# Expert tiles planned in the order in which their rows are complete, and each pair's outputs read back, summed on three engines and stored among the later tiles

**Profiler page.** One profiled execution on the slowest core, in us unless ns is written; L12 is line 12 of the kernel. 1 busy time (PEld: TensorE's weight loads), 2 busy tenths in 40 slices (PEclk: granted clock), 3 DMA queues, 4 the chain that ended last, 5 costly groups with the idle time before them and its releaser, 6 DMA issues.

```text
span 497.9 us, 13000 instructions
## 1 busy us (share of the span) xinstructions
PE 397.9 (80%) x4092; PEld 306.5 (62%) x4092; DVE 384.4 (77%) x1397; ACT 322.4 (65%) x651; POOL 245.0 (49%) x289
## 2 busy tenths in 40 slices
PE   1457599999999999999999976986999999993000
PEld 0235376677767776767677754675888899992000
DVE  1776788999999998999999875297566777662787
ACT  2345469888988888788888855884665666661000
POOL 2524334255755575556545543357756566666000
PEclk9997799999999999999999999799999999998555
DMA  8563534555575567557656536435545556522998
GB/s 241 151 161 94 148 116 136 155 172 157 169 227 164 176 207 214 156 165 220 198 153 214 162 117 175 131 94 153 176 157 171 151 168 181 171 99 84 332 383 296
DMA packets 74442, 87.09 MB, mean 175 GB/s; under 512 B 9437, under 2 KB 65226, under 8 KB 74250
## 3 DMA queue, kind: packets, MB, share of 16 engines
q1 hardware_dynamic: 66666, 67.39, 46.0%
q0 software_dynamic: 6816, 18.65, 10.2%
q10 hardware_dynamic: 896, 0.23, 0.2%
HBM read 51.07 MB, written 35.18 MB: 173 GB/s over the span
## 4 chain that ended last, share of the span: by engine, by line
PE 29%; DVE 25%; issue 13%; DMA 13%; ACT 8%; POOL 6%; SPq 5%; ACTq 1%; POOLq 0%; DVEq 0%
PE ps_J L970 7%; PE ps_F L970 6%; PE ps_S L970 5%; DMA y_got<-store_y 4%; DMA x_in<-in_x 4%; SPq L503 3%; PE ps_T L980 2%; PE ps_R L1147 2%; DVE lg L1425 2%; PE ps_S L1072 2%; POOL store_x L656 2%; ACT xn_B L740 2%; PE ps_O L1085 2%; SPq L490 1%; DVE xs L1491 1%
## 5 line engine op out<-in xcount | busy, mean ns | idle before, releaser
L662 POOL DMA_INDIRECT store_y<-y_out,y_row x78 | 78.0, 999 | 41.1 <-DVE y_out L1792 25.3
L656 POOL DMA_INDIRECT store_x<-xn_E,slot_u x64 | 65.3, 1020 | 27.7 <-issue 16.9
L796 ACT ACTIVATE prob<-ps_S 128x512 f32<-128x512 f32 x128 | 72.1, 592 | 4.7 <-PE ps_S L1072 4.6
L1780 DVE TENSOR_TENSOR h_lo<-h_f,h_hi 128x512 f16<-128x512 f32 x39 | 27.2, 698 | 33.0 <-ACT h_hi L857 33.0
L1072 PE MATMUL ps_S<-q_stack,k_stack 128*128 128x256 f16 x256 | 43.4, 284 | 4.4 <-issue 2.5
L1085 PE MATMUL ps_O<-prob,v_wide 128*32 128x128 f32 x1024 | 42.5, 285 | 0.3 <-ACT prob L796 0.3
L629 POOL TENSOR_TENSOR rstd_B<-var_B,minus_half 128x2 f32<-128x2 f32 x16 | 11.8, 734 | 56.7 <-DVE var_B L1351 56.7
L849 ACT ACTIVATE h_f<-ps_F,bin_t 128x256 f32<-128x256 f32 x56 | 23.5, 471 | 22.5 <-PE ps_F L970 22.5
L970 PE MATMUL ps_J<-wout_hi,h_hi 128*128 x112 | 30.6, 273 | 8.5 <-DVE y_out L1792 6.1
L1072 PEld LDWEIGHTS ps_S<-q_stack,k_stack 128*128 128x128 f16 x256 | 21.8, 100 | 22.1 <-ACT prob L796 13.3
L634 POOL TENSOR_TENSOR inv_norm<-norm2c,minus_half 128x2 f32<-128x2 f32 x16 | 11.1, 692 | 44.7 <-DVE norm2c L1417 44.7
(11 more groups left out here) (263 smaller groups left out, 1400.0 us busy)
## 6 DMA issues: line engine op xcount, KB each, us to landing
xb<-store_x SPq DMA_DIRECT2D x39, 257.0 KB, 3.0
parts_scratch<-parts SPq DMA_DIRECT2D x32, 256.0 KB, 2.3
k_stack<-parts_scratch SPq DMA_DIRECT2D x64, 128.0 KB
q_stack<-parts_scratch SPq DMA_DIRECT2D x128, 64.0 KB, 2.3
y_got<-store_y SPq DMA_DIRECT2D x16, 512.0 KB, 5.6
x_in<-in_x SPq DMA_DIRECT2D x16, 256.0 KB
c_in<-in_ctx SPq DMA_DIRECT2D x16, 256.0 KB, 4.8
out<-result SPq DMA_DIRECT2D x16, 256.0 KB, 4.6
```

Source lines behind the costliest of these rows:

```text
L656: pool.indirect_dma_start(store_x, bass.IndirectOffsetOnAxis(slot_u[q][:, at:at + 1], 0), xn_e[q][:, at, :], None).then_inc(s_scat[q], 16)
L662: pool.indirect_dma_start(store_y, bass.IndirectOffsetOnAxis(y_row[n][:, b:b + 1], 0), y_out[n][:, b, :], None).then_inc(s_y_kept[n], 16)
L796: act.activation(prob[m % PROBS][:, 2 * n:2 * n + 2, :, :], bank_s[n], ACT.Sigmoid, scale=float(HD) ** -0.5).then_inc(s_prob[n], 1)
L1780: dve.tensor_tensor(h_lo[q][:, :, :], h_f32[q][:, :, :], h_hi[q][:, :, :], ALU.subtract) .then_inc(s_h_lo, 1)
```

**Old kernel.**

| | us |
|---|---|
| median of 3 runs (lowest, highest) | 501.11 (499.15, 502.76) |
| the profiled execution, its own time | 500.1 |
| its span | 497.9 |

**Reference program.**

```python
probs = softmax(x2 @ router_w); top_p, top_e = top_k(probs, 2)       # 8 experts, 4096 tokens
h = gelu(xd @ w_in[e] + b_in[e]);  y = (h @ w_out[e] + b_out[e]) * sp   # per token and choice, e = its expert
out = x + tanh(g_ffn[1]) * (y of the first choice + y of the second)    # (32, 128, 256) f32
```

**Patch.** Three things. **The order of tiles.** The counts after 8, 12, 14 and 16 pairs are kept (`STAGES`, `seen`). Both plans now list first the blocks that are full after the first stage, then those that the next one fills, and so on; every array that ran over 8 experts runs over stages times experts. The generators give way at the same places in DVE's order as before (18 and 25 calls), with 25 and 31 instructions in them. `load_block(0)` now waits for step 24 of `early_plan`, its last but one, while it waited for the third from last. `tiles_of` says after how many tiles a pair's outputs are all there: 24 for pairs 0 to 7, 31 for 8 to 11, 35 for 12 and 13, all 39 for 14 and 15.

**The place of the read-back.** SP issues the read of pair i - 32 behind the load of tile i, from i = 32 on, and the store of the pair four before it behind that, with five buffers for four. DVE sums pair i - 30 at the end of iteration i, from i = 30 on, so pairs 0 to 10 are summed in the loop of tiles and 11 to 15 behind it.

**The sum.** DVE adds both first choices and the second choice of the pair's first sequence. For the second sequence, ACT multiplies the second choice by its gate (`scale_second`, at the end of its iteration i) and POOL adds it (`sum_choices`, behind the two scatters of tile i - 2).

The rest of the diff merges semaphores (`s_gates` also counts the temperature; `s_set` and `s_set_a` take over single ones) and puts scratch arrays in one room. Cut to its core:

```diff
+STAGES = (8, EARLY_PAIRS, 14, NP)
 # SP
+            def load_outputs(n):
+                k = n % PICK_BUFS
+                need(sp, s_fin, n + 1 - PICK_BUFS)
+                need(sp, s_sum, n + 1 - PICK_BUFS)
+                if n == 0 or tiles_of(n) > tiles_of(n - 1):
+                    for i in range(YB):
+                        sp.wait_ge(s_y_kept[i], 16 * SUB * len(range(i, tiles_of(n), YB)))
+                at = LEFT + 2 * n * TOP * 128
+                sp.dma_start(y_got[k][:, :, :], store_y[at:at + 2 * TOP * 128]
+                             .rearrange("(b s k) d -> s b (k d)", b=2, k=TOP)).then_inc(s_got[k], 16)
+            def store_pair(n):
...
+                sp.wait_ge(s_fin, n + 1)
+                sp.wait_ge(s_sum, n + 1)
+                sp.dma_start(out[2 * n:2 * n + 2].rearrange("b s d -> s b d"), result[k][:, :, :]).then_inc(s_out[k], 16)
             for i in range(2, TILES):
                 load_block(i)
+                if i >= READ_AT:
+                    load_outputs(i - READ_AT)
+                    store_pair(i - READ_AT + 1 - PICK_BUFS)
+            for n in range(TILES - READ_AT, NP):
+                load_outputs(n)
+                store_pair(n + 1 - PICK_BUFS)
+            for n in range(NP + 1 - PICK_BUFS, NP):
+                store_pair(n)
 # POOL
+            def sum_choices(n):
+                k = n % PICK_BUFS
+                pool.wait_ge(s_half, 2 * n + 2)
+                pool.wait_ge(s_scaled, n + 1)
+                pool.tensor_tensor(result[k][:, 1, :], result[k][:, 1, :], y_got[k][:, 1, D:TOP * D], ALU.add)\
+                    .then_inc(s_sum, 1)
             for i in range(2, TILES):
                 for b in range(SUB):
                     keep_block(i, b)
+                if i >= ADD_AT - 2:
+                    sum_choices(i - ADD_AT + 2)
+            for n in range(TILES + 2 - ADD_AT, NP):
+                sum_choices(n)
 # ACT
+            def scale_second(n):
+                k = n % PICK_BUFS
+                act.wait_ge(s_got[k], 16 * (n // PICK_BUFS + 1))
+                if n == 0:
+                    act.wait_ge(s_gate, 8)
+                act.activation(y_got[k][:, 1, D:TOP * D], y_got[k][:, 1, D:TOP * D], ACT.Copy,
+                               scale=gate_all[:, 2 * n + 1, 1:2]).then_inc(s_scaled, 1)
 # DVE
             def rank_picked(p):
...
+                if p + 1 in STAGES:
+                    dve.tensor_tensor(seen[:, STAGES.index(p + 1), :], rank[p % 2][:, 2, :],
+                                      route[:, K_CAP:K_CAP + NE], ALU.subtract).then_inc(s_seen, 1)
             def early_plan():
+                n, m, k = EARLY, 2 * 128 * EARLY_PAIRS // BLK, 2
+                c = k * NE
+                over, gained, passed, beyond = rooms(early_room, (k, NE, m), (k, NE, NE), (n, c), (n, NE))
...
             def final_plan():
+                n, late, k = PLANNED - EARLY, TILES - EARLY, len(STAGES)
+                c = k * NE
+                over, gained, passed, beyond, lasts = rooms(q_blank[0], (k, NE, TOKENS // BLK), (k, NE, NE), (n, c),
+                                                            (n, NE), (n, NE))
...
+                step(dve.tensor_tensor(passed[:, :, :], flat(end, k).unsqueeze(1).broadcast_to([128, n, c]),
+                                       const(K_BLK + EARLY, n).unsqueeze(2).broadcast_to([128, n, c]), ALU.is_le))
+                yield
+                after(14)
+                step(dve.tensor_tensor(passed[:, :, :], passed[:, :, :], skip[:, :].unsqueeze(1).broadcast_to([128, n, c]), ALU.mult))
+                yield
+                after(15)
+                step(dve.tensor_reduce(row_sum[:, :], passed[:, :, :], AX, ALU.add))
...
+            def add_first(n, b):
+                k = n % PICK_BUFS
+                dve.wait_ge(s_got[k], 16 * (n // PICK_BUFS + 1))
...
+                dve.scalar_tensor_tensor(out=result[k][:, b, :], in0=y_got[k][:, b, 0:D],
+                                         scalar=gate_all[:, 2 * n + b, 0:1], in1=xs[:, 2 * n + b, :], op0=ALU.mult,
+                                         op1=ALU.add).then_inc(s_half, 1)
+            def add_second(n):
+                k = n % PICK_BUFS
+                dve.wait_ge(s_half, 2 * n + 1)
+                dve.scalar_tensor_tensor(out=result[k][:, 0, :], in0=y_got[k][:, 0, D:TOP * D],
+                                         scalar=gate_all[:, 2 * n, 1:2], in1=result[k][:, 0, :], op0=ALU.mult,
+                                         op1=ALU.add).then_inc(s_fin, 1)
                 add_bias(i - 2)
...
+                if i >= ADD_AT:
+                    add_first(i - ADD_AT, 0)
+                    add_first(i - ADD_AT, 1)
+                    add_second(i - ADD_AT)
-            for n in range(BATCH):
...
+            for n in range(TILES + 2 - ADD_AT, NP):
+                add_first(n, 0)
+                add_first(n, 1)
+                add_second(n)
-EARLY_STEPS, PLAN_STEPS = 16, 25
+EARLY_STEPS, PLAN_STEPS = 24, 31
-PICK_BUFS = 4
+PICK_BUFS = 5
+READ_AT, ADD_AT = 32, 30
+def tiles_of(pair):
+    stage = min(n for n in STAGES if n > pair)
+    return max(EARLY + NE, 2 * stage + NE - 1)
```

More of the change, by code:

```diff
@@ L21 @@
+import math
 from contextlib import ExitStack
@@ L1593, in early_plan @@
                 yield
                 after(2)
-                step(dve.tensor_reduce(n_blocks[:, :], over[:, :, 0:m], AX, ALU.add))
+                step(dve.tensor_tensor(added[:, 0:k, :], cuts[:, 1:k + 1, :], cuts[:, 0:k, :], ALU.subtract))
+                after(2)
+                step(dve.tensor_reduce(ahead[:, 0:k], cuts[:, 0:k, :], AX, ALU.add))
                 yield
+                after(2)
+                step(dve.scalar_tensor_tensor(out=stage_base(k), in0=over_stages(const(K_ID, NE), k), scalar=float(CAP // BLK),
+                                              in1=cuts[:, 0:k, :], op0=ALU.mult, op1=ALU.add))
@@ L1597, in early_plan @@
                 after(3)
-                step(dve.tensor_tensor(ends[:, :, :], tri, over_rows(n_blocks[:, :], NE), ALU.mult))
+                step(dve.tensor_tensor(gained[:, :, :, :], tri.unsqueeze(1).broadcast_to([128, k, NE, NE]),
+                                       added[:, 0:k, :].unsqueeze(2).broadcast_to([128, k, NE, NE]), ALU.mult))
                 yield
-                after(4)
-                step(dve.tensor_reduce(end[:, :], ends[:, :, :], AX, ALU.add))
+                after(6)
@@ L1631, in early_plan @@
                 yield
-                after(17)
-                step(dve.tensor_scalar(used_on[:, 0:NE], used[:, 1:NE + 1], float(CAP // BLK), None, ALU.add))
+                after(18)
+                step(dve.tensor_tensor(beyond[:, :, :], caps[:, :].unsqueeze(1).broadcast_to([128, n, NE]),
+                                       row_at[:, 0:n].unsqueeze(2).broadcast_to([128, n, NE]), ALU.is_le))
+                yield
+                after(18)
+                step(dve.tensor_copy(table[:, 0, 0:n], row_at[0:1, 0:n]))
@@ L1634, in early_plan @@
+                yield
+                after(21)
+                step(dve.tensor_scalar(table[:, LINES.index("out_bias_at"), 0:n], owner[0:1, 0:n], float(D), None,
+                                       ALU.mult))
+                after(15)
+                step(dve.tensor_tensor(cuts[:, 0, :], used[:, 0, :], used[:, 1, :], ALU.add))
                 yield
@@ L1662, in final_plan @@
                 yield
[L1663 to L1664 removed]
+                after(5)
+                step(dve.tensor_tensor(added[:, :, :], cuts[:, 1:, :], cuts[:, 0:k, :], ALU.subtract))
                 yield
[L1666 removed]
+                after(5)
+                step(dve.tensor_reduce(ahead[:, :], cuts[:, 0:k, :], AX, ALU.add))
```

297 lines of the change are left out of this document (158 added, 139 removed).

**After the run.** Run time went down by 2.7%.

The changed kernel takes 486.77 us in the median (484.30 to 487.77, ten runs) beside 499.94 us (497.13 to 503.72, ten runs) for the kernel before on the same chip: a ratio of 0.973, interval [0.9697, 0.9764]. The forecast was 485, the range 475 to 496. The profiled execution took 484.9 us with a span of 482.7; before, 500.1 and 497.9. So 15.2 us of span are to be explained in this pair of traces; the medians differ by 13.2, and the forecast had 16.

A forecast was written before the change was run, and what follows sets the result against it. The tail was taken as bound by DMA, the loop of tiles by PE. 497.9 - 27.7 + 8 + 1.6 + 2.2 = 482.0 us of span, 484.2 with 2.2 outside it, so a median of 485; range 475 to 496.

The forecast's parts named there:

- Term 1: Tail after the last scatter's landing: only two pairs' reads and sums and the last stores remain, 10.5 for 38.2 us, -27.7.
- to 7.2; the store lands 2.1 at least: Tail: the last sums end 7.2 us after the last scatter's landing, then the store takes at least 2.1; 9.8 in all.
- Term 2: Loop of tiles from iteration 30: added sums on DVE and POOL and their interference cost +8 us, between +3.4 and +18.
- The bare +3.4: Loop: POOL's 11 tiles of 2.54 and 10 sums of 0.75 move the last scatter's end from 458.3 to 461.6.
- Term 3: Early plan: larger arrays and seven more instructions delay the last pair's query DMAs, +1.6 us (0.8 to 2.2).
- a delay goes straight through: Early plan: PE already waited 2.5 us for the last pair's queries, so any delay counts in full, +1.6 us.
- Term 4: Final plan: larger arrays and six more instructions, less 2.56 us of cover, +2.2 us (1 to 3.5).
- DMA in the loop: nothing: Loop: 285 GB/s, 356 with stores for three iterations, against 353 seen in the tail; no cost, covered by 15 us of prefetch.
- A: Loop rival: the DVE and POOL lock holds in full, scatters wait out the sums; loop +18, median 495; chance 0.14.
- B: Rival: no interference in the loop, plans at lower bounds, tail 9.5; 477.6 us, or 476 if DVE sets the loop; chance 0.18.
- C: Loop rival: reads starve the loop; at 16 us for a landing it gives 21 us, median 506; chance 0.04.
- D: Rival: a misread SP wait leaves all reads behind the last tile, nothing gained, 505 us; chance 0.01.

The follow-up runs named there:

- the last kernel: All sums by DVE with the new tail order, pairs 11 to 15 summed only after POOL issued its last scatter: 479.92 us, ratio 0.9604 to the kernel before.

**Why the prediction was right, and where not.**

The total was right to 1.8 us: the mechanism of the gain, reads of finished pairs beside PE's tiles, is what happened. Its terms were off by more, with opposite signs: +5.2 on the tail against -1.4 on the loop, -2.4 on the early plan and -0.6 on the final one. That they cancel to 0.7 us of span is in part luck; and this trace, at 484.9, lies 1.9 below the median of its kernel.

**Term 1, the tail, -22.5 for -27.7: mis-sized.** The step "to 7.2; the store lands 2.1 at least" took the landing of the last store for the end. 478.1 - 467.0 = 11.1 us is the tail as the term counts it, against 10.5 (the second read took 5.4 for 4.2). The other 4.6 us are POOL's closing drain. The row was in the trace before, hidden by 33 us; when work is moved to POOL's end, the cover is gone, and the prediction did not name it. The run with pairs 14 and 15 on DVE and the tiny addition in the kernel before show it from both sides.

**Term 2, the loop, +6.3 (and +0.3 of landing) for +8: size near, one step wrong.** The bare +3.4 rested on POOL with 3.29 a tile; DVE, with 3.25, is as near to that, and without the meeting of the two the loop took 3.21. The 0.4 a tile for "what the two engines do to each other" was put on the scatters. Beside the sums they stayed at 0.97. What got longer, 0.5 each, is `h_lo` and POOL's sum, in every other tile: 3.49 and not 3.21. So the forecast period "3.5 to 3.8" was hit at its lower edge, and the sign "scatters beside `result` with over 1.2 us" was not seen; POOL's last scatter came 7.0 us later, not 12. That 12 itself was the sum of terms 2 to 4.

The Trainium skill ("SBUF — State Buffer", section "Who interferes with whom") infers that descriptor generation isn't held up by a `tensor_tensor`. The changed kernel's loop alone, with its scatters at 0.97, would bear that out. The eight long scatters of the kernel before speak against it, as each ends 0.83 or 0.84 us behind the `tensor_tensor` in which it began. The scatters of 5.24 and 5.23 us under DVE's run of `scalar_tensor_tensor`, and 0.96 with the run held back, speak against carrying it over to that instruction. So the prediction doubted the right half of the rule, and missed the condition: a scatter pays when it starts inside such an instruction, and in the loop of the changed kernel it starts ahead of `h_lo`. Its other half, that two such instructions exclude each other, agrees with the loop in so far as both get longer, but there by 0.5 each and not by a whole instruction of one of them.

**Term 3, the early plan, +1.6: wrong; measured about nothing.** One step is plainly wrong: the text has arrays of 384 elements, twice; with m = 12, they have 192, at 0.36. The first four calls grew from 1.03 to 1.23 us (288.21 to 289.44), by 0.2 and not 0.85. The step "a delay goes straight through" failed too. In this one pair the queries go out 0.8 us later, counted from the `xt_lo_E` ahead of the plan; over all traces the same stretch varies by 1.5 us with the same work, and the ones with the new plan lie on both sides of those with the old.

**Term 4, the final plan, +1.6 for +2.2: right,** inside its bounds of 1 to 3.5, and the cover of 2.56 was used up as said. The plan grew by 4.15 us there (1.59 and the cover), not 5.1, and the loop behind it gave nothing back (113.73 for 113.61), though the prediction reached its 2.2 by counting on that. Plans together: +2.2 us (0.8 to 3.7) in the run with the plans alone, for 3.8.

**"DMA in the loop: nothing" was right for this kernel only.** Over 427.5 to 456 us it was 331 GB/s with the engines busy for 99%, where the prediction had 285, and 356 for three iterations only; it hides behind DVE. With DVE's work taken away it costs 2.3 us.

**The rivals.** A (the lock in full, scatters waiting out the sums) did not happen in the loop; its like happened behind the loop once all sums were DVE's. B (all hides) failed by the meeting and the drain. C and D are out: no DVE wait for reads stands in the loop, and two reads, not more, lie behind the last scatter. A sum in C is off: with 16 us for a landing and its own 3.6 us for a tile the loop would give 19 and not 21, so 504 and not 506.

**What to carry to other kernels.**

Find which engine's last instruction will come late after the change, and what its closing step costs there: here the program ends no sooner than 7.0 us behind POOL's last instruction, free as long as POOL stops early. Before splitting a small sum over three engines, price it on one: DVE alone did the loop in 3.45 us for a tile against 3.49, and without the drain. Where DVE gets a long unbroken run of work with all inputs in SBUF, put the last scatters of POOL ahead of it, not beside it, as the last kernel did.

**What the runs showed of the hardware that I had not expected.**

- POOL's closing drain ends about 6.8 us after POOL's last operation: 458.26 to 465.0 before, 475.72 to 482.5 after, 467.97 to 474.8 with pairs 14 and 15 on DVE, 493.06 to 499.8 with the tiny addition. Where it is the last, the program ends 0.2 later.
- A scatter that begins inside a DVE instruction with both inputs in SBUF ends 0.83 to 0.86 us behind it: the eight long ones of the kernel before (1.14 to 1.47 for 0.96), and those beside `h_lo` in the two kernels with a new order in the loop. In these it matters where the scatter starts, not how much such work DVE has.
- DVE's `h_lo` (0.68) and POOL's addition (0.74) took about 1.25 each when they met, and their normal times when POOL's had 2 columns. Which of them waits for which, and in what portions, was not shown; POOL's times in the trace are rough.
- An indirect scatter of 0.96 us took 5.24 and 5.23 us while DVE ran sums without a gap, and ended 0.84 and 0.82 us behind the whole run. Others in such a run were held for one sum only: the one just ahead of it took 1.00, and the last one of the changed kernel 1.25, of which the trace shows

```profile
463.87 0.87 DVE L1913 SCALAR_TENSOR_TENSOR result<-y_got,gate_all,xs 128x256 f32<-128x256 f32 x2
...
464.32 1.25 POOL L681 DMA_INDIRECT store_y<-y_out,y_row  x1 [0.30 <-issue]
```

It ends 0.83 us behind the second of these two sums (464.74), and DVE went on adding to 467.72. Why one scatter is let go between two sums and another is not stays open; no run tells it.
